# Softmax division moved to the output of one self-attention, and another attention's output gather moved between engines

### Which function is being tuned?

```python
def _sdpa(q, k, v):
    scale = 1.0 / np.sqrt(D)                      # D = 8
    s = jnp.einsum('bqhd,bkhd->bhqk', q, k) * scale
    p = jax.nn.softmax(s, axis=-1)
    return jnp.einsum('bhqk,bkhd->bqhd', p, v)

h = _ln(x)
qkv = (h @ Wqkv + bqkv).reshape(Bx, Nx, 3, H, D)
q, k, v = (qkv[:, :, 0], qkv[:, :, 1], qkv[:, :, 2])
a = _sdpa(q, k, v).reshape(Bx, Nx, C)             # self_attention
x = x + (a @ Wos + bos)
h = _ln(x)
q = (h @ Wq + bq).reshape(Bx, Nx, H, D)
kv = (context @ Wkv + bkv).reshape(Bx, Mx, 2, H, D)
k, v = (kv[:, :, 0], kv[:, :, 1])
a = _sdpa(q, k, v).reshape(Bx, Nx, C)             # cross_attention
x = x + (a @ Woc + boc)
...                                               # feed-forward, then two more blocks
```

### Which lines change?

In `self_attention` the exponentials are transposed undivided; eight more products with the constant 0/1 mask of the heads form each head's sum beside the output, and VectorE takes the reciprocal of the sums, multiplies the output with it and adds the bias. The sum over the weights, the reciprocal of 16 sums and the multiplication of all the weights are gone. In `cross_attention` ScalarE copies the weighted sums out of PSUM in slot 5, and GpSimd, after the second of its three key splits, does the masking and adding that VectorE did; TensorE turns the maxima in slot 1 of the next step, no longer in slot 11, and VectorE copies them out there.

```diff
@@ -428,17 +428,16 @@
         e = pair("e", [128, HQ])
-        total, inv = sb("total", [128, H]), sb("inv", [128, H])
-        pr = pair("pr", [128, HQ])
+        inv, out = sb("inv", [128, KK]), sb("out", [128, KK])
         pt = pair("pt", [KK, HALF, 128])
...
         names = ("set_once", "q_copied", "h_doubled", "k_spread", "s_done", "top_ready", "s_shifted", "exped",
-                 "summed", "inverted", "p_ready", "p_turned", "p_copied", "v_done", "v_ready", "o_done", "o_out")
+                 "inverted", "divided", "p_turned", "p_copied", "v_done", "v_ready", "o_done", "o_out")
         (set_once, q_copied, h_doubled, k_spread, s_done, top_ready, s_shifted, exped,
-         summed, inverted, p_ready, p_turned, p_copied, v_done, v_ready, o_done, o_out) = (sem(s) for s in names)
+         inverted, divided, p_turned, p_copied, v_done, v_ready, o_done, o_out) = (sem(s) for s in names)
         beat = sem("beat")
@@ -496,12 +495,12 @@
                     if live(1):
-                        pe.wait_ge(p_ready, n)
+                        pe.wait_ge(exped, n)
                         for j in range(HALF):
...
                             last = pe.transpose(tp[0:KK, j // 4, 128 * (j % 4):128 * (j % 4) + 128],
-                                                pr[1 - p][:, KK * j:KK * j + KK], m.ident[:, :])
+                                                e[1 - p][:, KK * j:KK * j + KK], m.ident[:, :])
                             if j % 4 == 3:
@@ -512,11 +511,18 @@
                                 for g in range(4):
-                                    last = pe.matmul(op[32 * g:32 * g + 32, NQ * b:NQ * b + NQ],
-                                                     vs[p][:, b, a, 32 * g:32 * g + 32],
-                                                     pt[p][:, 2 * g + a, 64 * b:64 * b + NQ],
-                                                     start=a == 0, stop=a == 1, tile_position=(0, 32 * g),
-                                                     skip_group_check=True)
+                                    pe.matmul(op[32 * g:32 * g + 32, NQ * b:NQ * b + NQ],
+                                              vs[p][:, b, a, 32 * g:32 * g + 32],
+                                              pt[p][:, 2 * g + a, 64 * b:64 * b + NQ],
+                                              start=a == 0, stop=a == 1, tile_position=(0, 32 * g),
+                                              skip_group_check=True)
+                        for a in range(2):
+                            for g in range(4):
+                                last = pe.matmul(op[32 * g:32 * g + 32, KK:2 * KK].rearrange("p (b q) -> p b q", b=2),
+                                                 m.mask_pair[:, D * a + 32 * g:D * a + 32 * g + 32],
+                                                 pt[p][:, 2 * g + a, :].rearrange("p (b q) -> p b q", b=2)[:, :, 0:NQ],
+                                                 start=a == 0, stop=a == 1, tile_position=(0, 32 * g),
+                                                 skip_group_check=True)
                         last.then_inc(o_done, 1)
@@ -546,7 +552,7 @@
                         if live(3):
-                            act.wait_ge(p_ready, n - 2)
+                            act.wait_ge(p_turned, 2 * n - 4)
                         act.activation(e[1 - p][:, :], shifted[:, :], ACT.Exp, scale=SCALE).then_inc(exped, 1)
@@ -577,19 +583,6 @@
-                def weights(n, p, live):
-                    dve.wait_ge(exped, n + 1)
-                    dve.reduce_sum(total[:, :], heads(e[p][:, :]), axis=AX.X).then_inc(summed, 1)
-                    dve.wait_ge(summed, n + 1)
-                    if live(1):
-                        dve.wait_ge(p_ready, n)
-                    dve.reciprocal(inv[:, :], total[:, :]).then_inc(inverted, 1)
-                    dve.wait_ge(inverted, n + 1)
-                    if live(2):
-                        dve.wait_ge(p_turned, 2 * n - 2)
-                    dve.tensor_tensor(heads(pr[p][:, :]), heads(e[p][:, :]), spread(inv), ALU.mult
-                                      ).then_inc(p_ready, 1)
-
                 def step(n, p, live):
@@ -597,10 +590,12 @@
                         dve.wait_ge(o_done, n - 1)
-                        dve.tensor_scalar(m.att[:, pair_tokens(n - 2)], op[:, 0:KK], m.bqkv[:, 2:3], None, ALU.add
+                        dve.reciprocal(inv[:, :], op[:, KK:2 * KK]).then_inc(inverted, 1)
+                        dve.wait_ge(inverted, n - 1)
+                        dve.tensor_tensor(out[:, :], op[:, 0:KK], inv[:, :], ALU.mult).then_inc(divided, 1)
+                        dve.wait_ge(divided, n - 1)
+                        dve.tensor_scalar(m.att[:, pair_tokens(n - 2)], out[:, :], m.bqkv[:, 2:3], None, ALU.add
                                           ).then_inc(o_out, 1)
-                    if live(0):
-                        weights(n, p, live)
                 sweep(dve, step, 2, total=PAIRS)
@@ -882,6 +877,7 @@
         masked = sb("masked", [128, 3, NQ])
+        raw, pair_sum = sb("raw", [128, 4 * NQ]), sb("pair_sum", [128, NQ])
         stp = ps("stp", [128, 4, BANK])
@@ -900,10 +896,12 @@
         SCORE_AT = 2
+        TURN_AT = 1
         WEIGH_AT = {7: (2, 0), 10: (2, 1), 1: (3, 2), 4: (3, 3)}
...
         SETS = 6
-        ones_set = sem("ones_set")
+        ones_set, o_evicted, o_paired, gather_beat = (
+            sem(s) for s in ("ones_set", "o_evicted", "o_paired", "gather_beat"))
         beat = sem("beat")
@@ -989,9 +987,25 @@
+                def gather(a):
+                    wait_apart(pool, o_evicted, a + 1, gather_beat)
+                    pool.tensor_tensor(masked[:, :, :], raw[:, 0:3 * NQ].rearrange("p (h q) -> p h q", h=3),
+                                       m.mask_triple[:, :].rearrange("p (h o) -> p h o", o=1)
+                                       .to_broadcast([128, 3, NQ]), ALU.mult).then_inc(o_masked, 1)
+                    pool.tensor_copy(m.rb[:, tokens(a)], raw[:, 3 * NQ:4 * NQ])
+                    pool.wait_ge(o_masked, a + 1)
+                    pool.tensor_tensor(pair_sum[:, :], masked[:, 0, :], masked[:, 1, :], ALU.add
+                                       ).then_inc(o_paired, 1)
+                    pool.wait_ge(o_paired, a + 1)
+                    pool.tensor_tensor(m.ra[:, tokens(a)], pair_sum[:, :], masked[:, 2, :], ALU.add
+                                       ).then_inc(o_out, 1)
+
                 def step(n, p, live):
...
                         spread_queries(n - 1, 1 - p, live)
+                    if live(3) and not live(0):
+                        gather(n - 3)
+                        pool.wait_ge(o_out, n - 2)
                     if live(0):
@@ -1003,9 +1017,11 @@
                             split_keys(n, p, k, live)
+                            if k == 1 and live(3):
+                                gather(n - 3)
                     if live(1):
                         lay_shift(n - 1, 1 - p, live(0))
-                sweep(pool, step, 1)
+                sweep(pool, step, 3)
@@ -1078,7 +1094,7 @@
                         if not first:
-                            pe.wait_ge(o_masked, 2 * a)
+                            pe.wait_ge(o_evicted, a)
                     for j in range(GROUP * k, GROUP * (k + 1)):
@@ -1091,6 +1107,10 @@
                     for s in range(NJ):
+                        if s == TURN_AT and live(2):
+                            pe.wait_ge(top_ready, n - 1)
+                            pe.wait_ge(v_laid, 3 * n - 3)
+                            pe.transpose(pp[0:NT, 0:128], top[:, :], m.ident[:, :]).then_inc(top_turned, 1)
                         if s in WEIGH_AT:
@@ -1105,10 +1125,6 @@
                             score(n - 3, 1 - p, NJ + s - SCORE_AT, False)
-                        if live(1) and s == NJ - 1:
-                            pe.wait_ge(top_ready, n)
-                            pe.wait_ge(v_laid, 3 * n)
-                            pe.transpose(pp[0:NT, 0:128], top[:, :], m.ident[:, :]).then_inc(top_turned, 1)
                 sweep(pe, step, 3)
@@ -1147,25 +1163,17 @@
                             exponentials(n - 3, NJ + j - SCORE_AT, True)
+                        if j == GATHER_AT and live(3):
+                            act.wait_ge(weighed, NJ * (n - 2))
+                            if live(4):
+                                act.wait_ge(o_out, n - 3)
+                            act.activation(raw[:, :], pvp[:, 0:4 * NQ], ACT.Copy).then_inc(o_evicted, 1)
                 sweep(act, step, 3)
...
                     dve.memset(ks[p][:, :, :], 1.0).then_inc(ones_set, 1)
-
-                def gather(a, live3):
-
-                    dve.wait_ge(weighed, NJ * (a + 1))
-                    if live3:
-                        dve.wait_ge(o_out, a)
-                    dve.tensor_tensor(masked[:, :, :], pvp[:, 0:3 * NQ].rearrange("p (h q) -> p h q", h=3),
```

(16 more changed lines are left out.)

### Where does the old version spend its time?

One profiled execution on the slowest core, in us unless ns is written; L12 is line 12 of the kernel. 1 busy time (PEld: TensorE's weight loads), 2 busy tenths in 40 slices (PEclk: granted clock), 3 DMA queues, 4 the chain that ended last, 5 costly groups with the idle time before them and its releaser, 6 DMA issues. The chain is left out here.

```text
span 1962.7 us, 58482 instructions
## 1 busy us (share of the span) xinstructions
PE 1698.0 (87%) x21268; PEld 1156.1 (59%) x21268; DVE 1385.4 (71%) x2156; ACT 1262.3 (64%) x2273; POOL 834.7 (43%) x986
## 2 busy tenths in 40 slices
PE   7986676889999999999888888467999999999988
PEld 7963342556666666566644655344777777777754
DVE  7866966666667666666433334894999999999983
ACT  4433333767777777777723344455999999999963
POOL 5616504544545454545200000752555555555530
PEclk9988986999999999999998999559999999999989
DMA  9600002343443444444224990001111111111100
GB/s 388 227 1 1 0 32 49 82 93 94 92 102 90 94 100 92 101 93 101 45 96 180 362 350 33 1 3 49 45 47 47 47 47 47 47 47 44 35 1 19
DMA packets 48980, 168.00 MB, mean 86 GB/s; under 512 B 14992, under 2 KB 15504, under 8 KB 48912
## 3 DMA queue, kind: packets, MB, share of 16 engines
q1 hardware_dynamic: 48912, 167.09, 28.0%
HBM read 129.25 MB, written 0.92 MB: 66 GB/s over the span
## 5 line engine op out<-in xcount | busy, mean ns | idle before, releaser
L1176 DVE TENSOR_REDUCE c_part<-c_mxp 128x2 f32<-128x1000 f32 x288 | 345.5, 1200 | 149.0 <-PE c_mxp L1052 148.6
L1120 ACT ACTIVATE c_e<-c_stp 125x896 f32<-125x896 f32 x384 | 346.4, 918 | 125.9 <-PE c_stp L1069 120.6
L1828 ACT ACTIVATE c_e<-c_sp,alpha 128x750 f32<-128x750 f32 x448 | 393.3, 901 | 33.4 <-PE c_sp L1773 33.4
L1849 DVE TENSOR_SCALAR c_pt<-c_tp 125x768 bf16<-125x768 f16 x448 | 244.8, 549 | 35.4 <-PE c_tp L1786 28.1
L1863 DVE TENSOR_SCALAR c_ph<-c_e,c_inv 128x1500 f16<-128x1500 f32 x224 | 243.5, 1087 | 0.1
L1773 PE MATMUL c_sp<-c_ki,c_qb 128*128 128x375 bf16 x896 | 218.3, 326 | 14.1 <-ACT c_e L1828 11.8
L1786 PE MATMUL c_tp<-ident_h,c_ph 128*128 128x128 f16 x2688 | 222.3, 219 | 2.8 <-DVE c_pt L1849 2.8
L1786 PEld LDWEIGHTS c_tp<-ident_h,c_ph 128*128 128x128 f16 x2688 | 187.3, 98 | 59.3 <-issue 2.5
L1741 POOL TENSOR_SCALAR c_total<-c_half,pack_ 128x1 f32<-128x1 f32 x224 | 146.5, 654 | 176.4 <-ACT c_e L1828 141.2
L976 POOL TENSOR_TENSOR c_qs<-c_topt,pack_ 7x384 f16<-7x384 f16 (+1 forms) x128 | 68.5, 553 | 289.9 <-DVE c_topt L1190 287.4
L1087 PE MATMUL c_pvp<-c_e,c_vx 125*32 125x168 f32 (+1 forms) x6144 | 174.9, 262 | 1.0 <-ACT c_e L1120 1.0
(11 more groups left out here) (246 smaller groups left out, 3088.8 us busy)
## 6 DMA issues: line engine op xcount, KB each, us to landing
c_ct<-in_ctx_turned SPq DMA_DIRECT2D x64, 750.0 KB, 4.2
l_cn<-in_ctx_rows SPq DMA_DIRECT2D x32, 774.0 KB, 5.1
f_cn<-in_ctx_rows SPq DMA_DIRECT2D x32, 774.0 KB, 5.6
c_ks<-c_kh SPq DMA_DIRECT2D x512, 46.9 KB, 2.1
f_ct<-in_ctx_turned SPq DMA_DIRECT2D x32, 750.0 KB, 7.0
c_ks<-c_kl SPq DMA_DIRECT2D x256, 46.9 KB, 2.1
pack_<-in_pack SPq DMA_DIRECT2D x4, 946.0 KB, 18.7
x_<-in_x_turned SPq DMA_DIRECT2D x1, 896.0 KB, 7.4
```

The source lines that it names most:

```text
L1120: act.activation(e[:, j % (2 * GROUP), :].rearrange("p (a c) -> p a c", a=2), stp[0:KP, 2 * (j % 2):2 * (j % 2) + 2, 0:448], ACT.Exp, scal ...
L1176: dve.reduce_max(part[:, t:t + 5:4, k:k + 1], mxp[:, 0:2, 0:500], axis=AX.X).then_inc(piece_max, 1)
L1828: act.activation(e[t % E_BUFFERS][:, HALF * h:HALF * h + HALF] .rearrange("p (k c) -> p k c", k=2), sp_[:, 2 * h:2 * h + 2, 0:375], ACT.Ex ...
L1849: dve.tensor_scalar(pt[p][:, 6 * h:6 * h + 6, 128 * t:128 * t + 128], tp[0:KP, h, 0:6 * 128].rearrange("p (j c) -> p j c", j=6), HALF_ROUN ...
```

### How long did it take before?

| | before |
|---|---|
| time, median of 3 runs | 1957.63 us |
| the profiled execution: time, span | 1964.5 us, 1962.7 us |
| busy: TensorE, VectorE, ScalarE, GpSimd | 1698.0, 1385.4, 1262.3, 834.7 us |
| mean granted TensorE clock | 0.942 of full speed |
| self-attention of l1, first and last exponential | 164.8 and 263.5 us |
| cross attention of l1, busiest group (line 1176) | 326.3 us in 150 to 930 us |

### Did it help?

Faster: a run takes 1.4% less time than it did.

The changed kernel takes 1932.03 us, the median of 4 runs (1929.0 to 1937.22), against 1957.79 us before in the same comparison (1955.69 to 1961.12). The ratio is 0.9859, with a 95% interval from 0.9835 to 0.9882: 25.8 us less. The profiled execution took 1929.0 us, with a span of 1927.2 us.

The account below looks back on a forecast made before the run. VectorE was taken to set the self-attention's pace, with little expected from the cross attention: 1957.6 - 30 (self-attention) - 2 (cross attention) = 1926 us, range 1915 to 1940 us.

Parts of the forecast that it names:

- the order of the work: Self-attention rival: TensorE getting exponentials without waiting for the division counts, VectorE's time matters little; no chance given.
- A pair takes 4.8 to 5.1 us, 30 us less in all: Self-attention: a pair falls from 6.93 us by some 1.9 us, which over 16 pairs is 30 us.
- 4.58 us of work on VectorE: Self-attention, VectorE's floor per pair: 6.93 us less the 3.53 us stretch, plus 0.85 us reciprocal and 0.33 us multiplication.
- two handovers: Self-attention: two more handovers per pair, estimated at 0.1 us each, raise VectorE's 4.58 us to 4.8 us.
- the bias at the 0.33 us: Self-attention on VectorE: the bias stays at 0.33 us, and the added multiplication takes about as long.
- The reciprocal of 128x112: Self-attention: the reciprocal added on VectorE takes 853 ns, as in the nearest row.
- TensorE alone would need 4.48 us: Self-attention: without its 2.45 us wait for the divided weights, TensorE needs 4.48 us of the 6.93 us pair.
- the eight added products fall into a gap: Self-attention: TensorE's eight added products fit where it waits for ScalarE's query copy.
- the removed stretch: Self-attention: VectorE's time from the sum to the end of the division, 3.53 us per pair, leaves its queue.
- The cross attention gives about 2 us: Cross attention: between 0.25 us lost and 0.3 us won per sequence; counted 0.05 us won, 2 us over 32.
- The wait of 0.48 us at the turning of the maxima: Cross attention: TensorE's 0.48 us wait goes, but the next score tile then waits for an exponential.
- the feared loss: Cross attention: late maxima and ScalarE's copy cost 1.1 us per sequence, 35 us, giving 1963 us; slower by over 0.2%: 0.03.

### Why was the prediction right, and where a term was off?

The main cause is the time that left VectorE's queue in the self-attention. Before, TensorE stood idle for some 2.45 us in each pair of sequences until VectorE had summed the exponentials, inverted the sums and multiplied all the weights, 3.53 us in one stretch. With the division put on the output, and nothing else changed, the kernel took 1931.25 us against 1960.29 us, a ratio of 0.9862, where the whole change has 0.9859; the stage fell from 113.4 to 85.2 us. That VectorE's queue and not the order of the work was the cause is shown by the changed kernel with one more sum per pair on VectorE, which nobody waits for: the stage went back up to 105.3 us and the kernel to 1951.17 us. TensorE's clock is not the cause either: from 180 to 220 us it was granted in full in both profiled executions, and there a pair took 6.79 and 6.93 us by turns before, and 4.77 and 4.93 us after.

- **A pair takes 4.8 to 5.1 us, 30 us less in all.** It takes 4.77 and 4.93 us, and the stage lost 28.2 us. Right.
- **How the 4.8 us is made up.** The forecast took 4.58 us of work on VectorE and two handovers at 0.1 us. The handovers are about as long as forecast: one pause of 0.16 us and one of 0.03 us. The 4.58 us is wrong in two terms that cancelled, and that is luck. It held 0.43 us in which VectorE, before the change, stood idle until the exponentials that it was to sum were there; this wait went with the sum. And it counted the bias at the 0.33 us that it took when it read PSUM; now the bias reads the product from SBUF and takes 0.80 to 1.00 us, as it is held until an instruction of GpSimd ends. With GpSimd nearly idle (it spread the keys of only one head in sixteen) the bias took 0.28 us and the pair 4.49 us.
- **The reciprocal of 128x112.** Forecast 853 ns, from a row of the same shape; measured 849 ns. Right.
- **TensorE alone would need 4.48 us.** With GpSimd nearly idle, and so the hold on VectorE taken away, the pair took 4.49 us. The number came out, but that it is TensorE's own time is not shown: in that kernel TensorE still waited 0.27 us for VectorE in every second pair. That the eight added products fall into a gap is right: TensorE's wait of 0.39 to 0.55 us ahead of the scores of a pair is gone in every second pair and 0.16 to 0.18 us in the others.
- **Why the removed stretch was so long.** The forecast took it whole and didn't ask. In the kernel before, the multiplication of the weights, with both operands in SBUF, took 1.91 to 2.15 us in ten of the sixteen pairs, beside GpSimd's spreading of keys, 1.33 us in one, and 1.09 us in five in which GpSimd started later or not at all. In the kernel before with GpSimd nearly idle it took 1.09 us in all of them, and a pair took 5.96 us and not 6.86 us. So of some 2 us that a pair won, about 0.9 us was the hold by GpSimd, and the change brought 0.5 to 0.7 us of it back with the bias.
- **The cross attention gives about 2 us.** With the cross attention alone changed, the ratio was 1.0008 (0.9992 to 1.0023): no gain that the times can show. From the ninth to the twenty-fifth turning of maxima a sequence took 19.92 to 19.95 us in the three traces of kernels with the old cross attention, and 19.85 to 19.89 us in the four with the new one: some 0.07 us less, 2 us over 32 sequences, as forecast. How it came about was forecast only in part. The wait of 0.48 us at the turning of the maxima went, and a wait of the next score tile for an exponential came, but the longer new wait, of the next product for the maxima on VectorE, was not foreseen: 7.8 and 3.8 us came between 300 and 820 us, and 12.1 us went. No wait of a score tile for the laid maxima, or of the weighted sum for ScalarE's copy, stands among TensorE's waits in that window, so the feared loss didn't come.
- **The time.** 1926 us was forecast and 1932.03 us measured, within the range of 1915 to 1940 us; 32 us less was forecast, and the medians fell by 25.8 us. In the profiled executions the two changed stretches lost 28.2 and 3.6 us. That this makes 31.8 us, almost the forecast, is partly chance: the whole cross attention took 670.3 to 673.8 us in the three traces with the old one and 668.6 to 672.0 us in the four with the new one. Executions of one kernel differ by more than the missing 6 us (eighteen of the kernel before took 1955.65 to 1966.8 us); why is open, as there is one trace of each kernel.

### What carries over to other kernels?

Divide where the data is smallest: 128x112 outputs with sums from eight more products on TensorE, which had a gap, cost VectorE 0.85 + 0.28 us a pair and a longer bias, and the division of the 128x896 weights with their sums 3.5 us. When a stage is paced by one queue, cost each of its new instructions from a row with the same source (SBUF or PSUM) and the same neighbours on other engines; the bias had a row of its own, but one that read PSUM. Take the queue's idle time out of such a sum: the 0.43 us ahead of the removed sum went with it. And look for instructions with a minimum far below the median before counting a gain: here both the removed multiplication and the new bias were held by GpSimd.

### What did the runs show of the hardware?

A VectorE instruction can be held until a GpSimd instruction ends. In the changed kernel the bias, SBUF to SBUF, started at 192.93 and ended at 193.73, and GpSimd's first instruction of 1.69 us had started at 191.97 and ended at 193.66. So it was in all ten pairs in which GpSimd was at work when the bias started: it ended 0.07 us after that instruction, and in the five pairs without one it took 0.28 us. In the kernel with the added sum it ended 0.07 us after GpSimd's second instruction. The multiplication of the kernel before, 1.09 us alone, ended 0.95 us after GpSimd's instruction in all eleven pairs in which one was under way. The product of the output and the reciprocal, with one operand in PSUM, took 0.27 to 0.28 us in every pair, beside the same GpSimd instructions. The sums over the exponentials took 1085 to 1087 ns, though GpSimd started during ten of the sixteen, and the added sum, from SBUF too, took its 1.08 us where it started 0.57 us before the end of a GpSimd instruction. The hold works in both directions: in the kernel before one instruction of GpSimd took up to 2541 ns, where its median is 1687 ns, and in the changed kernel none took over 1693 ns.

The Trainium skill, "SBUF — State Buffer", section "Who interferes with whom", calls the pair of ports that VectorE shares with GpSimd an exclusive lock. A VectorE instruction contends for it when it has two SBUF inputs and the GpSimd instruction reads SBUF, or when it runs in a two-port mode, which `tensor_scalar` can enter; whoever issues first has the pair for the whole instruction. The traces agree: the multiplication with two SBUF operands (1.09 us alone, up to 2.15 us beside GpSimd) and the bias from SBUF (0.28 and up to 1.78 us) were held, and the reductions and the product with a PSUM operand were not. That the bias runs in a two-port mode is inferred from its hold. The 1.78 us is that of the first pair, where the records put its start 0.02 us ahead of GpSimd's, so they do not settle the order of two starts as close as that.

The granted clock of TensorE is not the same from run to run in the self-attention of before. In the kernel before TensorE was busy for 11.80 us of the 20 us from 200 to 220 us, at a granted clock of 1.00 (2.4 GHz), and in the next 20 us the clock was 0.83. In the kernel with the cross attention alone changed, whose self-attention is the same, it was 0.83, 0.88 and 0.69 in the three stretches of 20 us from 180 to 240 us. These are mixtures of the two levels: its score products took from 539 ns (2.4 GHz) to 1009 ns (1.2 GHz). There the scores of one pair took 2.88 us, not 1.72 us, yet that pair was shorter than its neighbours (193.57 to 199.56, 5.99 us against 6.79 and 6.80 us): GpSimd waits for the scores too, so it started after the multiplication did, which took 1.09 us.

```profile
195.71 2.88 PE L486 MATMUL s_sp<-s_kb,s_ql 128*64 128x448 f32 x8 [0.22 <-ACT s_ql L538]
...
198.23 1.09 DVE L590 TENSOR_TENSOR s_pr<-s_e,s_inv 128x896 f32<-128x896 f32 x1
...
198.78 3.74 POOL L469 TENSOR_TENSOR s_kb<-k_,pack_ 128x896 f32<-128x896 f32 x2 [3.90 <-PE s_sp L486]
```
